# Product-key ring: the offset in two parts, the output norm on GpSimd, two rank buffers, and another order of maskers

## The chip, the cores and the metric

One core of one Trainium2 chip runs the whole kernel. The metric is device time in microseconds (us) of one execution, as the median of the runs shown. The profile and the trace come from one further execution with the hardware profiler on. Times in the trace count from the start of its span. PE is TensorE, PEld its weight loads, DVE is VectorE, ACT is ScalarE, POOL is GpSimd.

## The reference, cut to what matters

The input is 8 sequences of 512 tokens with 128 features. Six layers follow each other: a routed feed-forward, an attention, the same feed-forward again, a product-key memory, a latent attention, and the same product-key memory again. The change touches the product-key memory alone, which is computed twice:

```
h        = (x @ W_in.T) in 8 heads of 16
scores_a = h · keys_a   (64 per head)      scores_b = h · keys_b   (64 per head)
top 16 of each; all 16 x 16 sums of pairs; the best 16 sums are the chosen experts of 4096
out_head = sigmoid(h · u) * sum over the chosen of softmax(sum) * expert_v[expert]
out      = layer_norm(concat(out_head) @ W_out.T) * ln_w + ln_b          x = x + 0.5 * out
```

## The kernel before, in words

`peer_stage` computes this memory without a gather. For each token and head it needs a threshold: the score of the 16th best pair, turned into an offset. Then, for all 4096 experts, TensorE makes the sum of the two scores and the offset, the exponential of that sum is taken where the sum is not negative, everything else becomes zero, and the result is multiplied with the expert values.

**The ring.** The work of a sequence is cut in 128 slots (`SLOTS`): a slot is two heads and 128 of the 4096 experts, for 512 tokens, so a tile of 128 partitions by 1024. For slot p the engines do this:

- PE, `sums` (L1713): two bf16 matmuls into one of three pairs of PSUM banks (`DEPTH = 3`). It waits until the masker of slot p-3 has let go of the banks.
- ACT, `exponential` (L1852): the exponential of the PSUM tile into one of eight `weight` buffers in SBUF.
- The masker sets to zero what lies below the threshold. Three kinds exist. **D**: one DVE instruction (L1617) reads the sums in PSUM and the weights. **P**: two POOL instructions (L1676 makes a 0/1 mask from weight >= 1, L1679 multiplies), which need only SBUF, so that the banks are free after the exponential. **A**: ACT makes a very steep negative part of the sums (L1873, `below`), PE adds it to the sums with two more matmuls (`lower`, L1721, issued after the next slot's sums), and ACT takes the exponential after that. An A slot so costs ACT two instructions.
- PE, `mix` (L1736): for each two slots, eight matmul instructions with the expert values, accumulated over 32 chunks in one bank. It comes six slots later (`MIX_LAG`), in PE's order after `sums` and `lower`, and waits for the maskers of both slots.

`masker(p)` picks the kind from a string, by the place of the slot in its sequence: `MASKERS_BUSY` in slots 23 to 111 (`FIRST_TILE` to `LAST_TILE_END`), `MASKERS` in the others, `MASKERS_LAST` in all of the last sequence. Each engine's program is one loop over all slots (`each_slot`), with what else is to be done at fixed slot numbers. Every engine works in order; the slot numbers are the order written out by hand, and semaphores keep the engines together.

**What else runs in the slots of sequence `seq`.** For the next sequence `a`: slots 1 to 19 turn x, compute h and the split of h in bf16 parts (PE, ACT, and two POOL subtractions L1688 and L1692 at slots 11 and 17). From slot 23 on, each 21 slots, one of four tiles of 128 tokens is selected (`find_tile`): PE makes 512 scores twice (L1752), DVE finds the 16 best of each list in two rounds of eight (L1484, L1489, L1498) into `top`, POOL adds the candidate pairs into `cand` (`candidates`, L1662, seven instructions in four slots), DVE finds the best of these (L1504 to L1520) into `best`. Before the first round on the next tile DVE waits for POOL's candidates of the tile before (`cand_ready`), since there is one `top`. After the fourth tile, at slot 113 (`OFFSET`), `find_offset` makes the offsets of all four tiles on DVE, 12 small instructions (L1527 to L1556), most of them waiting for the one before. Then, at slots 115, 118, 121 and 124 (`TURN_SPLIT`), PE turns the split of a tile (L1841) and DVE copies it out of PSUM (L1644); the first `sums` of the next sequence wait for the last of these copies. At slots 116 and 120 DVE makes the moments and the layer norm of the sequence after that. For the previous sequence `b`: slots 13 to 20 turn back, project and normalise its output (`back`, `project`, `OUT_NORM`), and at slots 22, 23 and 24 DVE scales (L1575, with ln_w), shifts (L1575, with ln_b) and adds half of it to x (L1581, four instructions). ACT's copy of the next mixed group into the same buffer waits for this (`added`).

**Before the ring** there are 128 slots without a sequence to mix: the selection of sequence 0 runs alone (the prologue below). Ahead of all this stands a block of its own, with POOL alone, that fills `split` with zeros (L1465), and the barrier behind it. **After the ring** come the last mixes, the projection and the output norm of sequence 7, alone (the stage's end below).

## Time and profile before

| | us |
|---|---|
| runs of the kernel, lowest / median / highest of 3 | 5205.26 / 5216.25 / 5217.12 |
| the profiled execution: its own time | 5211.65 |
| its span in the trace | 5209.6 |
| first product-key stage, from its first to its last instruction | 1535.02 |
| second product-key stage | 1534.67 |
| busy, of the span: PE / DVE / ACT / POOL | 85% / 69% / 67% / 46% |

The two product-key stages are 59% of the span. A reader of the profile should not take the shares of busy time as they stand: they mix six layers. The page's costliest groups are those of the ring, and the view of windows tells what each engine did in a stretch of it. A busy PE is not PE at its peak, since matmuls overlap; consecutive DVE and ACT instructions overlap a little too, so that an instruction of 1.03 us can follow another after 0.90 us.

### The profile page before, as it was taken

The page shows a single profiled execution, that of the slowest core. Times are in us where ns is not written, and L with a number is a line of the kernel's source. Part 1 is how long each engine was busy: PE and PEld are TensorE (multiplying, and loading weights), DVE is VectorE, ACT ScalarE, POOL GpSimd, SP SyncE. Part 2 cuts the span into 40 slices and gives each one's busy share as a digit, 9 for nine tenths or more (in the row PEclk, how much of TensorE's full clock was granted, in tenths as well). Part 3 has the DMA queues.
Part 4 walks back from the last instruction along what each step waited for, and adds up shares of the span by engine and source line. Part 5 has one row for each costly group of instructions (what it writes and reads, how often), then busy time and mean ns, then how long its engine had stood idle before and what let it go on. Part 6 is the DMA issues. An engine that isn't in the chain of part 4 may idle for free. (4 is left out here: it accounts for less than half of the span.)

```text
span 5209.6 us, 76808 instructions
## 1 busy us (share of the span) xinstructions
PE 4407.5 (85%) x24684; PEld 1643.1 (32%) x24952; DVE 3570.4 (69%) x13030; ACT 3475.9 (67%) x5306; POOL 2416.2 (46%) x1627
## 2 busy tenths in 40 slices
PE   6889998897858888888888869999588888888887
PEld 3534444444522222222222134444222222222221
DVE  4656666665667777777777834544577777777787
ACT  2246666663319888888888713333288888888887
POOL 1144445541117558557756420000185576568564
PEclk9989999998969999999999968888699999999999
DMA  1000000000000000000000000000000000000000
GB/s 51 0 5 1 1 1 1 1 1 9 0 1 1 1 1 1 1 1 1 1 1 1 1 9 8 7 9 5 1 1 1 1 1 1 1 1 1 1 1 17
DMA packets 21102, 19.17 MB, mean 4 GB/s; under 512 B 8496, under 2 KB 16752, under 8 KB 20720
## 3 DMA queue, kind: packets, MB, share of 16 engines
q1 hardware_dynamic: 17360, 12.24, 1.0%
q8 instruction: 195, 3.19, 0.3%
q10 hardware_dynamic: 3360, 2.20, 0.1%
q14 instruction: 187, 1.53, 0.1%
HBM read 8.14 MB, written 2.10 MB: 2 GB/s over the span
## 5 line engine op out<-in xcount | busy, mean ns | idle before, releaser
L1852 ACT ACTIVATE peer_a_weight<-psum 128x1024 f32<-128x1024 f32 x1024 | 994.5, 1033 | 203.1 <-PE psum L1713 199.3
L1852 ACT ACTIVATE peer_b_weight<-psum 128x1024 f32<-128x1024 f32 x1024 | 994.6, 1034 | 202.8 <-PE psum L1713 199.0
L1617 DVE SCALAR_TENSOR_TENSOR peer_a_weight<-psum,peer_a_weight 128x1024 f32<-128x1024 f32 x595 | 714.0, 1219 | 298.1 <-ACT peer_a_weight L1852 295.8
L1617 DVE SCALAR_TENSOR_TENSOR peer_b_weight<-psum,peer_b_weight 128x1024 f32<-128x1024 f32 x595 | 713.9, 1219 | 297.9 <-ACT peer_b_weight L1852 295.7
L1713 PE MATMUL psum<-peer_b_split_t,table 128*128 128x512 bf16 x1915 | 555.6, 383 | 80.9 <-DVE peer_b_weight L1617 45.4
L1713 PE MATMUL psum<-peer_a_split_t,table 128*128 128x512 bf16 x1915 | 557.7, 385 | 77.6 <-DVE peer_a_weight L1617 42.3
L1736 PE MATMUL psum<-peer_a_weight,w_expert 128*32 128x512 f32 x4096 | 549.7, 609 | 11.7 <-ACT peer_a_mixed L1863 11.7
L1736 PE MATMUL psum<-peer_b_weight,w_expert 128*32 128x512 f32 x4096 | 548.5, 608 | 11.7 <-ACT peer_b_mixed L1863 11.7
L1676 POOL TENSOR_SCALAR peer_b_mask<-peer_b_weight 128x1024 bf16<-128x1024 f32 x170 | 473.6, 2786 | 180.4 <-ACT peer_b_weight L1852 171.4
L1676 POOL TENSOR_SCALAR peer_a_mask<-peer_a_weight 128x1024 bf16<-128x1024 f32 x170 | 473.0, 2782 | 181.1 <-ACT peer_a_weight L1852 172.1
L682 DVE CUSTOM_DVE_ANT_0 psum<-psum,w_causal_wide 128x128 f32<-128x128 f32 (+3 forms) x512 | 252.8, 494 | 308.9 <-PE psum L844 308.2
L1072 DVE CUSTOM_DVE_ANT_0 psum<-psum,w_causal_wide 128x384 f32<-128x384 f32 (+3 forms) x512 | 236.1, 524 | 320.8 <-PE psum L1149 320.5
L1239 ACT ACTIVATE lat_probs_t<-psum 128x256 f32<-128x256 f32 (+3 forms) x512 | 196.1, 437 | 374.8 <-PE psum L1168 374.8
L914 ACT ACTIVATE att_probs<-psum,att_neg_max 128x128 f32<-128x128 f32 (+3 forms) x512 | 271.6, 531 | 238.8 <-DVE att_neg_max L682 233.1
L1679 POOL TENSOR_TENSOR peer_a_weight<-peer_a_weight,peer_a_mask 128x1024 f32<-128x1024 f32 x170 | 363.5, 2138 | 14.2
L1679 POOL TENSOR_TENSOR peer_b_weight<-peer_b_weight,peer_b_mask 128x1024 f32<-128x1024 f32 x170 | 363.5, 2138 | 14.2
L1713 PEld LDWEIGHTS psum<-peer_a_split_t,table 128*128 128x128 bf16 x2048 | 156.0, 98 | 599.7 <-DVE peer_a_weight L1617 223.7
L1713 PEld LDWEIGHTS psum<-peer_b_split_t,table 128*128 128x128 bf16 x2048 | 155.6, 98 | 600.9 <-DVE peer_b_weight L1617 226.8
L1873 ACT ACTIVATE peer_b_below<-psum 128x1024 bf16<-128x1024 f32 x259 | 266.5, 1029 | 30.3 <-PE psum L1713 29.3
L1873 ACT ACTIVATE peer_a_below<-psum 128x1024 bf16<-128x1024 f32 x259 | 266.4, 1029 | 30.3 <-PE psum L1713 29.3
L1162 PE MATMUL psum<-w_att_Wv,lat_key_strips 32*128 32x512 f32 (+3 forms) x1024 | 250.7, 579 | 15.2 <-ACT lat_probs_t L1239 15.2
L663 DVE TENSOR_SCALAR att_probs<-att_probs,att_inverse 128x128 f32<-128x128 f32 (+3 forms) x512 | 243.9, 476 | 21.7
(392 smaller groups left out, 7084.9 us busy)
## 6 DMA issues: line engine op xcount, KB each, us to landing
lat_key_strips<-lat_all_key_t SPq DMA_DIRECT2D x128, 16.0 KB
out<-x_all SPq DMA_DIRECT2D x1, 2048.0 KB, 8.7
w_V<-in_V ACTq DMA_DIRECT2D x1, 512.0 KB, 9.2
w_att_Wq<-in_att_Wq ACTq DMA_DIRECT2D x1, 512.0 KB, 6.7
w_att_Wv<-in_att_Wv ACTq DMA_DIRECT2D x1, 512.0 KB, 7.7
w_K<-in_K SPq DMA_DIRECT2D x1, 512.0 KB, 7.7
w_att_Wk<-in_att_Wk SPq DMA_DIRECT2D x1, 512.0 KB, 7.5
w_att_Wo<-in_att_Wo SPq DMA_DIRECT2D x1, 512.0 KB, 8.9
```

The lines of the kernel that those rows point to most:

```text
L663: nc.vector.tensor_scalar(row, row, inverse[:, k], None, ALU.mult).then_inc(probs_ready, 1)
L682: nc.vector.tensor_tensor_reduce(scores, scores, w["causal_wide"][:, SEQ - width(s):SEQ], -1.0, -MASKED, ALU.add, ALU.min, neg_max[:, s % ...
L914: nc.scalar.activation(probs[:, s % RING, 0:width(s)], banks[SCORES[s % DEPTH]][:, 0:width(s)], ACT.Exp, bias=neg_max[:, s % RING:s % RING ...
L1072: nc.vector.tensor_tensor_reduce(made, made, w["causal_wide"][:, SEQ - (i + 1) * P:SEQ], -1.0, -MASKED, ALU.add, ALU.min, shift[:, quad % ...
L1162: nc.tensor.matmul(banks[TURNED_SCORES[v % DEPTH]][:, 0:(TILES - j) * P], key_strips[rows, seq % 2, quad % QUADS, j * P:(j + 1) * P], shif ...
L1617: nc.vector.scalar_tensor_tensor(e, pair_banks(p), 0.0, e, ALU.is_ge, ALU.mult).then_inc(dve_weight, 1)
L1676: nc.gpsimd.tensor_scalar(mask[:], e, 1.0, None, ALU.is_ge).then_inc(pool_mask, 1)
L1679: nc.gpsimd.tensor_tensor(e, e, mask[:], ALU.mult).then_inc(pool_weight, 1)
L1713: last = nc.tensor.matmul(pair_banks(p)[:, k, :], w["table"][:, h + k, c, :], split_t[:, p // SLOTS % 2, h + k, :], start=True, stop=True)
L1736: last = nc.tensor.matmul(banks[MIX_BANK][32 * k:32 * (k + 1), :], w["expert"][:, c, :], weight[:, p % RING, k % 2, :], start=(c == 0), st ...
L1852: nc.scalar.activation(weight[:, p % RING, :, :], pair_banks(p), ACT.Exp).then_inc(ready, 1)
L1873: nc.scalar.activation(below[:, nth % 2, :, :], pair_banks(p), ACT.Relu, scale=-STEEP).then_inc(below_ready, 1)
```

## The change

The three strings and the split of the slots:

```diff
-MASKERS_BUSY = "PADAPDADPADDPDAD"
+MASKERS_FRONT = "DPDDDDDPDDDDPDDD"
+MASKERS_BUSY = "PDADPDADPDADPDAD"
...
-            pattern = MASKERS_LAST if seq == SEQS - 1 else MASKERS_BUSY if busy else MASKERS
+            if at < len(MASKERS_FRONT):
+                pattern = MASKERS_FRONT
+            else:
+                pattern = MASKERS_LAST if seq == SEQS - 1 else MASKERS_BUSY if busy else MASKERS
```

`MASKERS` (`"DADDDADD"`) and `MASKERS_LAST` (`"DDPDDDDD"`) stay. In sequences 0 to 6 the 128 slots held 69 D, 37 A and 22 P; they hold 75 D, 28 A and 25 P after the change. Four of the nine A that go lie in slots 0 to 15 (which get 13 D and 3 P for 12 D and 4 A), five in slots 23 to 111, where every P stays in its place (24, 28, ... 108). In the last sequence 16 P become 17.

The offset, its slots and the moves that go with them:

```diff
-        OFFSET = LAST_TILE_END + 1
-        TURN_SPLIT = [OFFSET + 2 + 3 * t for t in range(TILES)]
-        MOMENTS, NORM = 116, 120
+        OFFSET = (LAST_TILE_END - 13, LAST_TILE_END + 1)
+        TURN_SPLIT = [OFFSET[0] + 6 + 4 * t for t in range(TILES - 1)] + [OFFSET[1] + 6]
+        MOMENTS, NORM = TURN_SPLIT[2] + 2, 125
...
-                def find_offset(a):
+                def find_offset(a, part, at):
...
+                    of = (slice(0, TILES - 1), slice(TILES - 1, TILES))[part]
...
-                    if s == OFFSET:
-                        find_offset(a)
+                    for part in range(2):
+                        if 0 <= s - OFFSET[part] < 4:
+                            find_offset(a, part, s - OFFSET[part])
...
-                                pe.wait_ge(offset_ready, a + 1)
...
+                            if t in (0, TILES - 1):
+                                pe.wait_ge(offset_ready, 2 * a + (1 if t == 0 else 2))
```

`find_offset` keeps its 12 instructions, but is called for tiles 0 to 2 in four steps (4, 3, 3 and 2 instructions) at slots 99 to 102, and for tile 3 in the same four steps at slots 113 to 116. The splits are turned at slots 105, 109, 113 and 119, the moments come at 115 and the norm at 125.

The output norm, off DVE and onto POOL; 0.5 goes into ln_w and ln_b once, by two ACT instructions ahead of the first layer:

```diff
-                    for at, op, vec in ((SCALE, ALU.mult, w["ln_w"]), (SHIFT, ALU.add, w["ln_b"])):
-                        if s == at:
...
-                            last = nc.vector.scalar_tensor_tensor(x, proj[:, t, :], 0.5, x,
...
+                    if b is not None and s == SCALE:
+                        pool.wait_ge(norm_used, b + 1)
+                        nc.gpsimd.tensor_tensor(
+                            proj, proj, w["ln_w"].unsqueeze(1).broadcast_to([P, TILES, DIM]),
+                            ALU.mult).then_inc(out_step, 1)
+                    if b is not None and s == SHIFT:
+                        pool.wait_ge(out_step, 2 * b + 1)
+                        nc.gpsimd.tensor_tensor(
+                            proj, proj, w["ln_b"].unsqueeze(1).broadcast_to([P, TILES, DIM]),
+                            ALU.add).then_inc(out_step, 1)
+                    if b is not None and s == ADD:
+                        pool.wait_ge(out_step, 2 * b + 2)
+                        x = x_all[:, b * TILES:(b + 1) * TILES, :]
+                        nc.gpsimd.tensor_tensor(x, x, proj, ALU.add).then_inc(added, 1)
```

In POOL's loop these stand behind the mask of the same slot, so the add of slot 24 comes after the P of slot 24.

Two rank buffers, and the filling of `split` without a block of its own:

```diff
-        top = sb("top", [P, LISTS, TOPK])
+        top = sb("top", [P, 2, LISTS, TOPK])
...
-                            if nth and half == 0:
-                                dve.wait_ge(cand_ready, nth)
+                            if nth >= 2 and half == 0:
+                                dve.wait_ge(cand_ready, nth - 1)
...
-        with nc.Block() as block:
-
-            @block.gpsimd
-            def _(pool):
-                nc.gpsimd.memset(split[:], 0.0)
...
                 norm.gpsimd(nc, pool, 1)
+                nc.gpsimd.memset(split[:], 0.0).then_inc(split_filled, 1)
```

ACT's first write into `split`, for sequence 0 at slot 9 of the prologue, waits for `split_filled`.

## Rows read from the trace of the kernel before

**Rows 1.** Windows, second stage: length, busy PE, PEld, DVE, ACT, POOL, granted clock, DMA.

```profile
3664.85:5199.52 1534.67, 1291.63 (x7248) 350.90 (x7382) 1177.74 (x4179) 1264.82 (x1379) 930.94 (x597) 0.97 0.00 1
```

**Rows 2.** Windows: prologue; sequence 3, slots 0-15, 16-22, 23-111, 112-127; sequence 7, slots 0-15, 23-43, 44-64.

```profile
3664.85:3751.18 86.33, 28.52 (x72) 12.30 (x74) 56.05 (x436) 4.74 (x10) 15.06 (x33) 0.52 0.00 0
4298.48:4322.78 24.30, 21.94 (x133) 8.05 (x134) 15.64 (x17) 21.95 (x29) 1.89 (x2) 1.00 0.00 1
4322.78:4332.95 10.17, 8.84 (x56) 2.68 (x56) 8.47 (x18) 10.17 (x14) 1.43 (x2) 1.00 0.01 2
4332.95:4458.04 125.09, 109.73 (x602) 27.43 (x606) 94.29 (x427) 110.74 (x119) 113.07 (x71) 1.00 0.00 1
4458.04:4481.66 23.62, 20.08 (x135) 5.92 (x136) 22.39 (x58) 18.96 (x21) 3.18 (x2) 1.00 0.00 1
5032.70:5051.70 19.00, 16.77 (x100) 3.90 (x101) 16.28 (x17) 16.23 (x18) 9.82 (x4) 1.00 0.00 0
5062.70:5089.80 27.10, 22.12 (x129) 4.42 (x132) 24.73 (x29) 20.83 (x21) 11.47 (x5) 1.00 0.00 1
5089.80:5113.30 23.50, 21.44 (x125) 4.17 (x128) 21.51 (x19) 20.49 (x21) 13.66 (x6) 1.00 0.00 1
```

**Rows 3.** Groups by line, sequence 3: busy us, mean ns | idle before, releasers.

```profile
L1617 DVE SCALAR_TENSOR_TENSOR peer_b_weight<-psum,peer_b_weight 128x1024 f32<-128x1024 f32 x69 | 83.3, 1219 | 39.1 <-ACT peer_b_weight L1852 39.0
...
L1676 POOL TENSOR_SCALAR peer_b_mask<-peer_b_weight 128x1024 bf16<-128x1024 f32 x22 | 61.3, 2785 | 11.4 <-ACT peer_b_weight L1852 10.1 <-POOL peer_b_weight L1679 1.3
L1679 POOL TENSOR_TENSOR peer_b_weight<-peer_b_weight,peer_b_mask 128x1024 f32<-128x1024 f32 x22 | 47.0, 2138 | 1.8
L1873 ACT ACTIVATE peer_b_below<-psum 128x1024 bf16<-128x1024 f32 x37 | 38.1, 1029 | 4.4 <-PE psum L1713 4.3
...
L1721 PEld LDWEIGHTS psum<-peer_b_below,w_minus_ident_bf 128*128 128x128 bf16 x74 | 5.0, 97 | 25.2 <-ACT peer_b_below L1873 23.3
...
L1688 POOL TENSOR_TENSOR peer_b_xn<-peer_b_h_tok,peer_b_split 128x512 f32<-128x512 f32 x1 | 1.2, 1162 | 27.2 <-ACT peer_b_split L1909 27.2
```

**Rows 4.** Waits of POOL, slots 24 to 113 of sequence 3: us in total, times, longest.

```profile
POOL peer_b_mask L1676 <- ACT peer_b_weight L1852: 10.1, 8, 4.3
```

**Rows 5.** Timeline (start, us, instruction [idle before]), slots 5 to 7 of sequence 3.

```profile
4306.23 0.59 PE L1721 MATMUL psum<-peer_b_below,w_minus_ident_bf 128*128 128x512 bf16 x2
...
4306.66 0.59 PE L1713 MATMUL psum<-peer_b_split_t,table 128*128 128x512 bf16 x2
...
4308.99 1.06 PE L1736 MATMUL psum<-peer_b_weight,w_expert 128*32 128x512 f32 x8 [1.73 <-ACT peer_b_mixed L1863]
```

**Rows 6.** Timeline of the prologue of the second product-key stage.

```profile
3664.85 3.51 POOL L1465 MEMSET peer_b_split<- 128x4096 bf16 x1 [169.35 <-POOLq L91]
3668.69 0.87 DVE L117 BATCH_NORM_STATS2 peer_b_stats<-x_all 128x6 f32<-128x128 f32 x4 [4.57 <-PEq L1461]
...
3695.09 1.15 DVE L1484 MAX8 peer_b_top<-psum 128x8 f32<-128x64 f32 x8 [2.00 <-POOL peer_b_cand L1662]
...
3735.65 0.17 DVE L1504 TENSOR_TENSOR peer_b_edge<-peer_b_cand 128x8 f32<-128x8 f32 x1 [1.92 <-POOL peer_b_cand L1662]
...
3743.19 0.69 DVE L1644 COPY peer_b_split_t<-psum 128x1024 bf16<-128x1024 bf16 x1 [1.15 <-PE psum L1841]
...
3751.18 1.02 ACT L1852 ACTIVATE peer_b_weight<-psum 128x1024 f32<-128x1024 f32 x1 [67.11 <-PE psum L1713]
```

**Rows 7.** Timeline of DVE, from the offset of sequence 3 to its first later idle time.

```profile
4461.99 0.22 DVE L1527 TENSOR_TENSOR peer_b_offset<-peer_b_best 128x32 f32<-128x32 f32 x1
...
4464.33 0.30 DVE L1556 TENSOR_TENSOR peer_b_split<-peer_b_offset_rest,peer_b_split 128x32 bf16<-128x32 f32 x1
...
4479.97 1.22 DVE L1617 SCALAR_TENSOR_TENSOR peer_b_weight<-psum,peer_b_weight 128x1024 f32<-128x1024 f32 x1 [0.39 <-ACT peer_b_weight L1852]
```

**Rows 8.** Timeline of the stage's end: DVE scales and shifts, then adds.

```profile
5197.17 0.69 DVE L1575 TENSOR_TENSOR peer_b_mixed<-peer_b_mixed,w_ln_w 128x512 f32<-128x512 f32 x1
...
5198.62 0.90 DVE L1581 SCALAR_TENSOR_TENSOR x_all<-peer_b_mixed,x_all 128x128 f32<-128x128 f32 x4
```

More of the change, by code:

```diff
@@ L1351, in peer_stage @@
         copies_ready = stage.sem("copies_ready")
+        split_filled = stage.sem("split_filled")
         scores_ready = stage.sem("scores_ready")
@@ L1375, in peer_stage @@
         norm_used = stage.sem("norm_used")
+        out_step = stage.sem("out_step")
         proj_ready = stage.sem("proj_ready")
@@ L1497, in find_tile @@
                             for n in lists:
-                                nc.vector.max(top[:, first + n, 8:16],
+                                nc.vector.max(top[:, nth % 2, first + n, 8:16],
                                               rest[:, first + n, :]).then_inc(top_ready, 1)
@@ new lines, in find_offset @@
+                def find_offset(a, part, at):
+                    of = (slice(0, TILES - 1), slice(TILES - 1, TILES))[part]
+                    kth, after = best[:, of, :, TOPK - 1], best[:, of, :, TOPK]
+                    if at == 0:
+                        chain.wait()
+                        if a:
+                            dve.wait_ge(split_turned, TILES * (a - 1) + (TILES - 1, TILES)[part])
+                        chain.did(nc.vector.tensor_tensor(offset[:, of, :], kth, after, ALU.add))
+                        chain.did(nc.vector.tensor_tensor(inside[:, of, :], edge[:, of, :], kth,
+                                                          ALU.is_lt))
+                        chain.did(nc.vector.scalar_tensor_tensor(scale[:, of, :], kth, -1.0,
+                                                                 best[:, of, :, 0], ALU.mult, ALU.max))
+                        chain.did(nc.vector.tensor_scalar(limit[:, of, :], best[:, of, :, 0], -1.0,
+                                                          REACH, ALU.mult, ALU.add))
+                    if at == 1:
+                        chain.wait()
+                        chain.did(nc.vector.scalar_tensor_tensor(scale[:, of, :], scale[:, of, :], -NEAR,
+                                                                 kth, ALU.mult, ALU.add))
+                        chain.wait()
+                        chain.did(nc.vector.scalar_tensor_tensor(scale[:, of, :], inside[:, of, :], FAR,
+                                                                 scale[:, of, :], ALU.mult, ALU.add))
+                        chain.wait()
+                        chain.did(nc.vector.scalar_tensor_tensor(offset[:, of, :], offset[:, of, :], 0.5,
+                                                                 scale[:, of, :], ALU.mult, ALU.max))
+                    if at == 2:
+                        chain.wait()
+                        chain.did(nc.vector.scalar_tensor_tensor(offset[:, of, :], offset[:, of, :], -1.0,
+                                                                 limit[:, of, :], ALU.mult, ALU.min))
+                        chain.wait()
+                        chain.did(nc.vector.tensor_copy(offset_slot(0)[:, of, :], offset[:, of, :]))
+                        chain.wait()
+                        chain.did(nc.vector.tensor_tensor(offset_rest[:, of, :], offset[:, of, :],
+                                                          offset_slot(0)[:, of, :], ALU.subtract))
+                    if at == 3:
+                        chain.wait()
+                        chain.did(nc.vector.tensor_copy(offset_slot(1)[:, of, :], offset_rest[:, of, :]))
+                        chain.wait()
+                        nc.vector.tensor_tensor(offset_slot(2)[:, of, :], offset_rest[:, of, :],
+                                                offset_slot(1)[:, of, :],
+                                                ALU.subtract).then_inc(offset_ready, 1)
@@ L1908, in _ @@
                                 act.wait_ge(split_turned, TILES * a)
+                            else:
+                                act.wait_ge(split_filled, 1)
                             nc.scalar.copy(slot(0), h_tok[:]).then_inc(part_ready, 1)
@@ L2035, in products @@
                     nc.scalar.activation(w["att_Wq"], w["att_Wq"], ACT.Copy, scale=HEAD_DIM ** -0.5)
+                    nc.scalar.activation(w["ln_w"], w["ln_w"], ACT.Copy, scale=0.5)
+                    nc.scalar.activation(w["ln_b"], w["ln_b"], ACT.Copy, scale=0.5)
                     keep(1, dq_uq_t[:], banks[4][:, 0:DIM])
```

54 lines of the change are left out of this document (4 added, 50 removed).

## The prediction

> **What bounds the kernel now.** I read the windows by stage first: the second product-key stage lasts 1534.67 us, with POOL busy for 930.94, DVE for 1177.74, ACT for 1264.82 [rows 1]. No engine is full over the stage, so the stage must be read in parts; I take peer_b and count everything twice, since the first stage runs the same code. Then the windows of its parts: a prologue of 86.33 us, eight sequences, an end. Sequence 3 stands for sequences 1 to 6 (183.18 us, the sum of its four parts), and its parts have different limits [rows 2]:
>
> - Slots 0 to 15, 24.30 us: PE and ACT are both busy for 21.9, DVE only for 15.64, POOL hardly at all.
> - Slots 16 to 22, 10.17 us: ACT is busy for all of it.
> - Slots 23 to 111, 125.09 us: POOL is busy for 113.07. Of its 22 masks a waiting one comes 0.16 us after the multiply before it, else at once; one P takes 2.785 + 2.138 us and two short gaps, 5.15 us in all [rows 2, 3]. POOL waited for ACT eight times, 10.1 us; 4.3 of it is the wait for the first P, so within the part it idles 5.8 us in seven waits, of which 7 times 0.16 is the gap it always has [rows 3, 4]. That leaves 4.7 us: no more can be gained here while the 22 P stay.
> - Slots 112 to 127, 23.62 us: DVE is busy for 22.39, and its first idle time after the offset is 0.39 us at 4479.97, 18 us later [rows 2, 7].
>
> The reader is to see that each part has another limit, so that each edit must be priced in the part where it falls.
>
> **The change, part by part** (negative is a gain; per stage unless said).
>
> Prologue. The memset and its barrier hold DVE from 3664.85 to 3668.69: they go, -3.84. Behind the first POOL instruction the memset's 3.51 us meet a need some 8 us later; it may disturb DVE's first norm, so I add 0.4 (bounds 0 and 1) [rows 6]. With two rank buffers the waits for candidates go: 2.00 us at each of three tile changes, of which PE's next scores, due about 1.0 us earlier, let only half be taken: -3.0 (bounds -2 and -4) [rows 6]. The offset: before, 15.5 us pass from the last tile's candidates to the first exponential. Now part 0 (about 2.6 us, as the offset of 4461.99 to 4464.63), the transposes and the copy of tile 0 (1.15 + 0.69) stand ahead of the point where DVE waits 1.92 for POOL; they overrun this wait and push that point by about 2.7. After it the first of them are gone and part 1 is spread between copies and moments: 3.8 of selection, two copies 1.4, part 1 2.4, moments 1.4, the last transposes and copy 1.8, the first sums 1.1, so 11.9. 2.7 + 11.9 - 15.5 is about -1.0 (bounds 0 and -3) [rows 6, 7]. Prologue: -7.4.
>
> Slots 0 to 15. Four A go. Each is one ACT instruction of 1.03 us and two PE matmuls that hold PE for 0.43 (4306.23 to 4306.66) [rows 3, 5]. PE and ACT being the two full engines here, 4 x 0.43 = 1.7 us goes for certain if PE sets the pace; besides, PE stands 1.73 us before the first mix of a group until ACT has copied the old one, and ACT is late there by the two instructions of the A of slot 5, so some 0.8 of this goes too [rows 5]. I take -2.4 in sequences 1 to 6 (bounds -1.2 and -4) and -1.7 in sequence 0, which has no such copy. The check from the same trace: sequence 7 does these slots in 19.00 us without A and without the preparation of a next sequence [rows 2]; that preparation adds some 3 us on PE, which gives about 22, or -2.3. The three P must not be late: each has five to six slots, some 7 us, until its mix, against 1 us of exponential and 5.15 of POOL. POOL has 3 x 5.15 + 2 x 1.16 to do in about 24 us; both subtractions stand behind a P and come up to 1 us later, where ACT needs them only slots on [rows 3]. Cost 0; if that cover is gone, see the last rival.
>
> Slots 16 to 22: ACT's work is the same, 0.
>
> Slots 23 to 111. Five A become D. PE waited 23.3 us for 37 of ACT's `below` tiles, 0.63 each, and works 0.43 [rows 3, 5], so up to 1.06 per A, 5 us, could be released; the scale, shift and add (0.69 + 0.69 + 0.90 or more) leave DVE, in front of whose masks PE waits [rows 8]. Against that, DVE takes five D of 1.22 and part 0 with the first copy, 3.3; it is busy for 94.29 of 125.09 and has the room, but masks stand behind these steps [rows 2, 3, 7]. POOL caps it: 4.7 us of idle, less the add that now stands between the first two P (1.16, as the subtraction of the same shape [rows 3]). 3.5 is the most, and nothing or a loss of 1.2 the least; I take -2.0, nearer the cap, since what is released exceeds it, in seven sequences. The two other output-norm instructions take 2.3 us of POOL where it waits 4.3 for its first P [rows 3, 4]: 0. Two rank buffers let DVE go on when POOL is late; priced with this.
>
> For this shape the trace has 1.16 us on POOL against 0.69 on DVE, a factor of 1.7, and the sum goes by 1.16 [rows 3, 8]. The Trainium skill, page "GPSIMD Engine Reference", section 4.1 "Engine selection", speaks against the move: two-input elementwise work belongs on VectorE and is about twice as slow on GpSimd. By it each of the three would take an estimated 1.4 us, and the kernel would come out about 4 us longer than by the rows.
>
> Slots 112 to 127. DVE sets the pace. Of its work one copy of four leaves (0.6 net), and a 2.6 us offset becomes one of about 2.4, as its 12 instructions cost mostly their start: -0.8 (bounds +0.5 and -2) in seven sequences [rows 2, 7]. The new steps let D masks pass between them, and PE's wait for the offset becomes short; with DVE full this is no gain of its own. The norm comes five slots later, three slots before PE needs it: 0.
>
> Sequence 7. DVE masks 7 of 8 slots. Slots 23 to 43 take 27.10 us, 44 to 64 23.50, with DVE busy for 24.73 and 21.51 [rows 2]: 3.6 us of which the scale, shift and add are most. I take -2.5 (bounds 0 and -3.6). One D becomes P, 0.
>
> Stage's end. Scale, shift and add run alone: 5197.17 to 5199.52, 2.35 us on DVE; on POOL 3 x 1.16 and two semaphores, 3.65: +1.3 (bounds +0.6 and +2) [rows 3, 8]. The two ACT instructions at the start of the kernel, on an eighth of the elements of ACT's 1.03 us row each [rows 3], cost 0.5 once (bounds 0 and 2).
>
> **The sum.** -7.4; -6 x 2.4 - 1.7 = -16.1; -14.0; -5.6; -2.5; +1.3: -44.3 per stage, -88.6 for two, +0.5: **-88**. Against the profiled execution's own 5211.65 us this is 5124 us. That execution lies 4.6 below the median of the runs shown and within their spread, so I keep the number. By the bounds, favourable and unfavourable ones all together, the change is about -165 to 0.
>
> **The rivals.**
>
> 1. The ring keeps its pace: the released PE and ACT time goes into new waits behind DVE, whose D masks stand behind selection steps, so that slots 0 to 111 gain nothing. For it: the long DVE steps, five D more. Against: slots 0 to 15, where DVE is busy for 15.64 of 24.30 [rows 2]. Left are the prologue, the tail and sequence 7: 2 x (-7.4 - 5.6 - 2.5 + 1.3) = -28, so 5184.
> 2. POOL isn't the cap, because its masks may fall further behind before PE needs them. Then nine A per sequence are worth 1.06 each, -9.5, with the tail -10.3 in seven sequences, -72: with prologue, sequence 7 and end -81 per stage, -161, so 5051. For it: PE is nowhere seen waiting for POOL in this stage. Against: POOL's masks already follow each other without idle time over much of slots 44 to 111.
> 3. The ring waits for POOL, and it gets slower. POOL's place is the mixes: a P that ends after its mix is due stops PE. With 3 P more and the norm, POOL's work in a sequence rises from 119 to about 138 us. If P of slots 7, 12, 28 and the P behind candidates were late by 1.5 to 2 us each, a sequence would lose 7 where I book a gain of 4.4, and end 2.6 up: +39 over fourteen sequences and two ends, less 15 in the prologues, so about 5236. It decides from the point where a P ends more than six slots after its exponential. The Trainium skill's twofold cost, cited above, works in this direction. The trace's spare 4.3 us before slot 24 and the seven waits speak against it [rows 4].
>
> **How the numbers follow.** A run of this kernel can tell 0.3%, 16 us, from no change. The forecast gets 0.62, rival 1 0.19, rival 2 0.12, rival 3 0.07. The forecast and rival 2 lie below by more than that wholly, rival 1 for the most part: faster 0.87. Same 0.07, from the near ends of rivals 1 and 3; slower 0.06. The range takes the forecast's own bounds of its middle terms, 5085 to 5165, and goes on to rival 1 with its uncertainty at 5190 and half way to rival 2 at 5070.
>
> **What would show it.** In the profile after: the stage's first exponential some 7 us earlier; slots 0 to 15 near 22 us with no A; slots 23 to 111 near 123 with POOL busy for all but some 5 us of them; slots 112 to 127 near 23 with DVE still full; POOL for 3.6 us at the stage's end. Wrong it would be if PE waits for POOL at its mixes, if slots 23 to 111 fall by more than 4 us, or if DVE is no longer full in the tail.

## The result, and the profile after

The changed kernel takes 5175.91 us, the median of four runs (5169.39 to 5191.85), against 5216.68 for the kernel before (four runs, too), a ratio of 0.9936 with a 95% interval of 0.9917 to 0.9955. That is 41 us faster; 88 were forecast. On a second chip, in the experiments below, the same pair took 5172.92 and 5238.68 us, a ratio of 0.9875 (0.986 to 0.989), which is 66 us. The changed kernel takes as long there as on the first chip, and the kernel before takes 22 us longer. No trace of the kernel before was taken on that chip, so what it spends them on is not known; the parts below are compared by their traces.

What the change touches is read better from the two product-key stages alone. They went from 1535.02 and 1534.67 us to 1516.38 and 1515.94, which is 37.4 of the 41. The code between and around them is the same, but the latent attention between them ran at a granted clock of 0.77 in the profiled execution after (684.58 us) and of 0.80 before (666.40 us); in a second profiled execution of the same changed kernel it took 661.23 us at 0.80. So the spans as a whole compare less well.

The windows of the changed kernel: stage; prologue; sequence 3 in slots 0 to 15, 16 to 22, 23 to 111, 112 to 127; sequence 7, slots 23 to 43; the stage's end. The columns are those of [rows 1].

```profile
3663.74:5179.68 1515.94, 1266.35 (x7123) 338.89 (x7256) 1235.29 (x4268) 1218.14 (x1316) 1066.28 (x665) 0.97 0.00 1
3663.74:3744.40 80.66, 28.50 (x72) 12.31 (x74) 60.40 (x448) 4.74 (x10) 15.05 (x33) 0.50 0.00 0
4288.07:4309.66 21.59, 20.16 (x124) 7.12 (x126) 15.97 (x16) 18.40 (x25) 14.77 (x7) 1.00 0.00 1
4309.66:4320.86 11.20, 9.30 (x58) 2.80 (x58) 9.84 (x21) 10.33 (x14) 3.25 (x3) 1.00 0.00 1
4320.86:4446.46 125.60, 108.20 (x604) 27.52 (x612) 102.44 (x442) 107.41 (x113) 118.21 (x75) 1.00 0.00 1
4446.46:4469.26 22.80, 19.20 (x118) 4.82 (x120) 20.56 (x54) 19.06 (x21) 1.48 (x2) 1.00 0.01 1
5043.06:5068.49 25.43, 23.50 (x129) 4.43 (x132) 22.74 (x22) 20.61 (x21) 14.81 (x8) 0.94 0.00 1
5162.85:5179.68 16.83, 6.25 (x48) 2.50 (x47) 6.36 (x19) 2.19 (x4) 5.67 (x5) 0.88 0.00 1
```

Held against [rows 2]: the prologue is 5.7 us shorter and slots 0 to 15 are 2.7 shorter, with ACT busy for 18.40 instead of 21.95. But slots 16 to 22 are 1.0 longer, and slots 23 to 111 did not get shorter at all: 125.60 for 125.09, with POOL busy for 5.1 us more and DVE for 8.2 more. Summed over the second stage, against the steps of the forecast (us; the parts are cut at ACT's exponentials of the slots named):

| part | before | after | change | forecast |
|---|---|---|---|---|
| prologue | 86.3 | 80.7 | -5.7 | -7.4 |
| slots 0 to 15, seven sequences | 167.6 | 149.1 | -18.5 | -16.1 |
| slots 16 to 22, seven | 71.0 | 78.9 | +7.9 | 0 |
| slots 23 to 111, seven | 874.3 | 879.3 | +5.0 | -14.0 |
| slots 112 to 127, seven | 168.6 | 161.3 | -7.3 | -5.6 |
| sequence 7 | 151.6 | 149.8 | -1.7 | -2.5 |
| stage's end | 15.3 | 16.8 | +1.6 | +1.3 |
| stage | 1534.7 | 1515.9 | -18.7 | -44.3 |

Against the forecast 25.6 us are missing per stage: 19.0 in slots 23 to 111, 7.9 in slots 16 to 22, 1.7 in the prologue and 1.1 in sequence 7 and the end, less 4.1 by which slots 0 to 15 and 112 to 127 gave more than forecast.

Two timelines show where the prologue and slots 16 to 22 lose (start, us, instruction). The prologue of the second stage after:

```profile
3666.26 3.51 POOL L1660 MEMSET peer_b_split<- 128x4096 bf16 x1
3666.35 4.08 DVE L130 TENSOR_SCALAR peer_b_xn<-x_all,peer_b_mean_var,peer_b_rstd 128x128 f32<-128x128 f32 x4 [1.12 <-POOL peer_b_rstd L142]
```

The norm's four DVE instructions take 4.08 us. The first of them starts 0.09 us behind POOL's memset and ends within 0.1 us of it, near 3669.8. The start of slot 16 of sequence 3 shows the same thing:

```profile
4308.62 2.14 POOL L1671 TENSOR_TENSOR peer_b_weight<-peer_b_weight,peer_b_mask 128x1024 f32<-128x1024 f32 x1
...
4309.72 1.07 DVE L1624 TENSOR_SCALAR peer_b_gate_exp<-peer_b_gate_exp 128x32 f32<-128x32 f32 x1
```

POOL's multiply of the P of slot 12 ends at 4310.76, and the DVE instruction on 32 elements (the `gate`) that began 1.04 us before ends at 4310.79. Before the change it took 0.17 us, with POOL idle.

Part 0 of the offset, in slots 99 to 102, runs beside POOL's masks and meets it again:

```profile
4429.66 0.95 DVE L1530 TENSOR_TENSOR peer_b_offset<-peer_b_best 128x24 f32<-128x24 f32 x1
...
4430.53 0.19 DVE L1531 TENSOR_TENSOR peer_b_inside<-peer_b_edge,peer_b_best 128x24 f32<-128x24 f32 x1
...
4432.36 2.14 POOL L1671 TENSOR_TENSOR peer_b_weight<-peer_b_weight,peer_b_mask 128x1024 f32<-128x1024 f32 x1
...
4433.52 1.02 DVE L1549 SCALAR_TENSOR_TENSOR peer_b_offset<-peer_b_offset,peer_b_limit 128x24 f32<-128x24 f32 x1
```

L1530 takes 0.95 us and L1549 takes 1.02, the latter up to the end of the multiply of 4432.36; on the 32 columns of [rows 7] the first took 0.22. In PE's list of waits for slots 100 to 111 of the changed kernel (what waited, for whom: us in all, times, longest) this line is new in its size:

```profile
PEld psum L1719 <- DVE peer_b_weight L1607: 2.9, 3, 1.4
```

PE's sums wait there 2.9 us for D masks. And the windows of the same slots, before and after, give DVE 14.88 us of work in 18.06, where it had 9.57 in 15.18:

```profile
4442.86:4458.04 15.18, 13.45 (x78) 3.13 (x78) 9.57 (x35) 14.23 (x17) 14.78 (x13) 1.00 0.01 1
4428.40:4446.46 18.06, 14.63 (x94) 4.05 (x94) 14.88 (x52) 14.38 (x15) 16.94 (x14) 1.00 0.00 0
```

**L**: the load itself, part 0 and the copies of tiles 0 to 2, moved into a stretch where PE needs DVE's masks at once. A third, **G**, was that POOL alone gates slots 23 to 100, so that any relief of POOL shortens them.

### The profile page after: what moved, and what is told of

It is laid out like the page before. It is cut to its first block and busy times, and to the rows that moved or that the text cites. A ratio compares the mean times of both kernels' runs of the same rounds, so it can differ in the third digit from the quotient of the medians.

```text
span 5190.1 us, 76390 instructions
## 1 busy us (share of the span) xinstructions
PE 4369.4 (84%) x24434; PEld 1624.3 (31%) x24700; DVE 3685.6 (71%) x13208; ACT 3383.0 (65%) x5182; POOL 2687.4 (52%) x1763
## 5 line engine op out<-in xcount | busy, mean ns | idle before, releaser
L1607 DVE SCALAR_TENSOR_TENSOR peer_b_weight<-psum,peer_b_weight 128x1024 f32<-128x1024 f32 x636 | 762.7, 1219 | 243.6 <-ACT peer_b_weight L1859 242.0
L1607 DVE SCALAR_TENSOR_TENSOR peer_a_weight<-psum,peer_a_weight 128x1024 f32<-128x1024 f32 x636 | 762.5, 1218 | 243.6 <-ACT peer_a_weight L1859 241.9
L1668 POOL TENSOR_SCALAR peer_b_mask<-peer_b_weight 128x1024 bf16<-128x1024 f32 x192 | 532.0, 2771 | 256.9 <-ACT peer_b_weight L1859 250.4
L1668 POOL TENSOR_SCALAR peer_a_mask<-peer_a_weight 128x1024 bf16<-128x1024 f32 x192 | 531.9, 2770 | 257.0 <-ACT peer_a_weight L1859 250.1
L1719 PE MATMUL psum<-peer_a_split_t,table 128*128 128x512 bf16 x1921 | 539.0, 383 | 75.9 <-DVE peer_a_weight L1607 50.9
L1719 PE MATMUL psum<-peer_b_split_t,table 128*128 128x512 bf16 x1921 | 539.7, 384 | 74.3 <-DVE peer_b_weight L1607 49.3
L1742 PE MATMUL psum<-peer_b_weight,w_expert 128*32 128x512 f32 x4096 | 547.1, 606 | 8.8 <-ACT peer_b_mixed L1870 8.8
L1742 PE MATMUL psum<-peer_a_weight,w_expert 128*32 128x512 f32 x4096 | 546.3, 606 | 8.8 <-ACT peer_a_mixed L1870 8.8
L1671 POOL TENSOR_TENSOR peer_a_weight<-peer_a_weight,peer_a_mask 128x1024 f32<-128x1024 f32 x192 | 410.7, 2139 | 16.0
L1671 POOL TENSOR_TENSOR peer_b_weight<-peer_b_weight,peer_b_mask 128x1024 f32<-128x1024 f32 x192 | 410.7, 2139 | 16.0
L845 PE MATMUL psum<-att_query_key_t 64*128 64x128 f32 (+3 forms) x1024 | 212.8, 488 | 44.1 <-ACT att_query_key_t L896 43.9
```

The costliest lines, as they stand in the source:

```text
L845: nc.tensor.matmul(banks[SCORES[(s + k) % DEPTH]][:, 0:width(s)], query_key_t[half, pair % 2, 0, i * P:(i + 1) * P], query_key_t[half, pai ...
L1607: nc.vector.scalar_tensor_tensor(e, pair_banks(p), 0.0, e, ALU.is_ge, ALU.mult).then_inc(dve_weight, 1)
L1668: nc.gpsimd.tensor_scalar(mask[:], e, 1.0, None, ALU.is_ge).then_inc(pool_mask, 1)
L1671: nc.gpsimd.tensor_tensor(e, e, mask[:], ALU.mult).then_inc(pool_weight, 1)
L1719: last = nc.tensor.matmul(pair_banks(p)[:, k, :], w["table"][:, h + k, c, :], split_t[:, p // SLOTS % 2, h + k, :], start=True, stop=True)
L1742: last = nc.tensor.matmul(banks[MIX_BANK][32 * k:32 * (k + 1), :], w["expert"][:, c, :], weight[:, p % RING, k % 2, :], start=(c == 0), st ...
```

## The experiments

Each edits the changed kernel unless said otherwise. The times of stages are those of the first and second product-key stage in the profiled execution. The kernel's times come from three chips, on which the kernel before took 5238.67, 5221.16 and 5238.68 us, and most are single runs; the edits are therefore compared by stages and parts.

**The offset in one piece** (back to slot 113, with its old turns and moments; the text of `find_offset` of before).

```diff
-        OFFSET = (LAST_TILE_END - 13, LAST_TILE_END + 1)
-        TURN_SPLIT = [OFFSET[0] + 6 + 4 * t for t in range(TILES - 1)] + [OFFSET[1] + 6]
-        MOMENTS, NORM = TURN_SPLIT[2] + 2, 125
+        OFFSET = LAST_TILE_END + 1
+        TURN_SPLIT = [OFFSET + 2 + 3 * t for t in range(TILES)]
+        MOMENTS, NORM = 116, 120
```

> The changed kernel with the offset back in one piece at slot 113, and the turns, moments and norm at their old slots. Measured by the two product-key stages (1516.4 and 1516.0 us in the changed kernel) and by the slots of sequence 3. Rival L (DVE simply has too much to do before slot 112): the same sign in slots 100 to 111, but what is taken away there comes back in 112 to 127, and the stage stays within 5 us. Rival B (the new order of maskers lengthens slots 100 to 111): nothing changes there.

Measured: stages of 1509.6 and 1508.6, 7 us faster each; kernel 5159.79 us. The windows of sequence 3, slots 23 to 111, 100 to 111 and 112 to 127, and then PE's wait for the masks in slots 100 to 111:

```profile
4292.98:4416.23 123.25, 107.08 (x588) 26.60 (x596) 97.90 (x427) 107.42 (x114) 116.52 (x75) 1.00 0.00 1
4400.50:4416.23 15.73, 13.52 (x78) 3.13 (x78) 10.37 (x37) 14.38 (x16) 15.25 (x14) 1.00 0.00 0
4416.23:4440.63 24.40, 21.27 (x134) 6.18 (x136) 22.54 (x56) 18.99 (x20) 3.09 (x2) 0.93 0.00 1
```

```profile
PEld psum L1713 <- DVE peer_b_weight L1602: 0.9, 1, 0.9
```

Slots 100 to 111 fall from 18.06 to 15.73, with DVE's work there from 14.88 to 10.37 and PE's wait from 2.9 to 0.9. Over the stage, slots 23 to 111 give 16.4 us back, the tail takes 6.3 and the prologue 1.9. Splitting the offset helped where it was meant to help, by 8.2 us, and cost twice as much where it was put. The 7 us per stage lie between what S and L had each expected, so this run does not decide between the two; the third reading in the expectation, that the order of maskers alone lengthens slots 100 to 111, falls.

**The output norm back on DVE.** (The scale by 0.5 of ln_w and ln_b goes back too.)

```diff
+                    for at, op, vec in ((SCALE, ALU.mult, w["ln_w"]), (SHIFT, ALU.add, w["ln_b"])):
...
-                    if b is not None and s == SCALE:
-                        pool.wait_ge(norm_used, b + 1)
```

> The changed kernel with scale, shift and add back on DVE. If GpSimd's queue sets the pace of slots 24 to 100 (theory G), the P of slot 28 starts 0.6 to 1.2 us earlier after that of slot 24, and slots 24 to 111 get 0.5 to 1.2 us shorter. If the relief of DVE was what shortened slots 23 to 43 (30.4 to 28.9 us), these get 1 to 1.5 us longer. Sequence 7 gets 1.8 us longer in slots 23 to 43, the end of each stage 1.6 us shorter.

Measured: stages of 1530.6 and 1532.8, 14 to 17 us slower; kernel 5207.7 us. Windows of sequence 3, slots 23 to 111 and 112 to 127:

```profile
4326.84:4454.18 127.34, 108.27 (x604) 27.52 (x612) 105.05 (x448) 107.42 (x113) 114.86 (x72) 1.00 0.00 1
4454.18:4478.55 24.37, 20.76 (x118) 5.29 (x120) 20.65 (x54) 19.06 (x21) 1.47 (x2) 0.93 0.00 1
```

Slots 23 to 111 grow by 1.7 us in each of six sequences (10.4 in the second stage), slots 23 to 43 of sequence 7 go back from 25.4 to 27.1, and the end saves 1.3. Sequence 7 as a whole is 1.5 us longer, so together this is 10.5 of 16.8; the rest is in the tails, at a granted clock of 0.93, which the section on the hardware takes up. Moving the norm was a gain of 1.7 us in each sequence that has a previous one to normalise. G does not show: the P of slot 28 starts 6.2 us after that of slot 24 with and without the move.

**The old maskers in slots 0 to 15.**

```diff
-            if at < len(MASKERS_FRONT):
-                pattern = MASKERS_FRONT
-            else:
-                pattern = MASKERS_LAST if seq == SEQS - 1 else MASKERS_BUSY if busy else MASKERS
+            pattern = MASKERS_LAST if seq == SEQS - 1 else MASKERS_BUSY if busy else MASKERS
```

> The changed kernel with the old maskers DADDDADD in slots 0 to 15. Slots 0 to 15 go from 21.6 back to about 24.3 us. Theory S says that the P of slot 12 holds up the gate instruction of slot 14 (1.17 us instead of 0.17): without it slots 16 to 22 go from 11.2 back to 10.2, so a sequence gets about 1.7 us longer and a stage 10 to 13. If slots 16 to 22 were longer for another reason (ACT's work falling there now), they stay at 11.2 and a stage gets about 20 us longer.

Measured: 1533.0 and 1532.2, 16.3 to 16.6 slower; kernel 5226.43 us. Windows of sequence 3, slots 0 to 15 and 16 to 22:

```profile
4312.91:4337.34 24.43, 22.06 (x134) 8.08 (x136) 15.63 (x17) 21.93 (x28) 1.88 (x2) 1.00 0.00 1
4337.34:4347.52 10.18, 8.85 (x57) 2.67 (x56) 8.46 (x18) 10.18 (x15) 1.44 (x2) 1.00 0.00 0
```

Both go back to the values of [rows 2]: 19.6 us are lost in seven fronts and 7.9 won in slots 16 to 22. The remaining 4.5 us of the second stage are mostly in the tails, at a lower granted clock, and at its end. The front's string brings both the gain and the new loss.

**The old order of the maskers in slots 23 to 111.**

```diff
-MASKERS_BUSY = "PDADPDADPDADPDAD"
+MASKERS_BUSY = "PADAPDADPADDPDAD"
```

> The changed kernel with the old order PADAPDADPADDPDAD in slots 23 to 111 (five A more, five D less per sequence). Theory G (GpSimd's 22 masks set the pace of these slots): the start of the P of slot 96 after that of slot 24 stays within 0.7 us of the changed kernel's 100.4, although ACT and PE have more to do. If the A that went are what shortened slots 24 to 96 (102.3 to 100.4 us), it goes to 102 or more. Slots 100 to 111 may get shorter in both, as DVE has fewer masks there.

Measured: 1510.4 and 1513.2, 3 to 6 us faster than the changed kernel; kernel 5190.13 us. Slots 23 to 111 of sequence 3:

```profile
4320.92:4445.61 124.69, 110.43 (x614) 28.58 (x622) 96.48 (x436) 110.47 (x119) 118.11 (x75) 1.00 0.00 1
```

The five A that became D are worth less than nothing: 0.9 us a sequence is lost with them. Slots 23 to 99 are 0.2 us shorter with the new order (107.5 for 107.7) and slots 100 to 111 are 1.1 longer (18.06 for 16.99), although both orders have three A there. The P of slot 96 starts 100.2 us after that of slot 24 with the old order, 100.4 with the new one, as G expects; the run with fewer P below tests G directly.

**The memset after the first norm.**

```diff
+                pool.wait_ge(xn_ready, 1)
                 nc.gpsimd.memset(split[:], 0.0).then_inc(split_filled, 1)
```

> The changed kernel, but GpSimd fills split with zeros only after DVE's first layer norm (it waits for xn_ready). Theory S: in the changed kernel this norm's first two instructions take 3.3 to 3.5 us while the fill runs (0.34 us without), so they fall to 0.34 and the prologue from 80.7 to about 77.7 us in each stage; nothing else moves. Rival: the prologue's shortfall (5.6 us gained where 7.4 were forecast) lies in the offset's steps; then it stays at 80.7 or gets longer, as ACT waits for the fill.

Measured: the prologue falls from 80.66 to 77.83 us in both stages; stages 1512.6 and 1509.6; kernel 5167.52 us. Timeline of the prologue:

```profile
3648.39 1.11 DVE L130 TENSOR_SCALAR peer_b_xn<-x_all,peer_b_mean_var,peer_b_rstd 128x128 f32<-128x128 f32 x4 [1.12 <-POOL peer_b_rstd L142]
...
3649.56 3.51 POOL L1661 MEMSET peer_b_split<- 128x4096 bf16 x1 [1.21 <-DVE peer_b_xn L130]
```

The same four norms take 1.11 us instead of 4.08, and the 2.97 between them is the prologue's 2.83 but for 0.14. S holds for this place.

**D instead of P in slot 12.**

```diff
-MASKERS_FRONT = "DPDDDDDPDDDDPDDD"
+MASKERS_FRONT = "DPDDDDDPDDDDDDDD"
```

> The changed kernel with D instead of P in slot 12. Theory S: the gate instruction of slot 14 falls from 1.17 to 0.17 us and slots 16 to 22 from 11.2 to about 10.2 us; slots 0 to 15 within 0.5 us; each stage 6 to 7 us shorter. Rival (slots 16 to 22 are longer because ACT's work moved there): no change.

Measured: slots 16 to 22 fall from 11.20 to 10.52 us (10.17 before the change), slots 0 to 15 stay at 21.58; stages 1512.3 and 1512.3; kernel 5165.29 us. The `gate` of sequence 3, in its timeline:

```profile
4286.33 0.17 DVE L1624 TENSOR_SCALAR peer_b_gate_exp<-peer_b_gate_exp 128x32 f32<-128x32 f32 x1
```

It is back at 0.17 us, and 5.2 of the 7.9 us per stage come back with it. The stages gain only 4, not the expected 6 to 7. The other 0.3 to 0.6 us per sequence in slots 16 to 22 stay unexplained.

**No P in slots 100 and 104**, so that part 0 meets no POOL mask.

```diff
+            if seq < SEQS - 1 and at in (100, 104):
+                return "D"
```

> The changed kernel with D instead of P in slots 100 and 104 of sequences 0 to 6, so that GpSimd rests while DVE makes the offset of tiles 0 to 2, and DVE gets two masks of 1.22 us more. Theory S: the first and eighth offset instructions fall to 0.2 us, and slots 100 to 111 get 1 to 2 us shorter in spite of the two masks. Rival L (DVE is overloaded there): they get 1 to 2 us longer.

Measured: stages of 1512.8 and 1512.6, kernel 5172.42 us; slots 100 to 111 of sequence 3 go from 18.06 to 17.86 only. Part 0 in DVE's timeline, and PE's wait for the masks:

```profile
4413.16 0.19 DVE L1532 TENSOR_TENSOR peer_b_offset<-peer_b_best 128x24 f32<-128x24 f32 x1
...
4417.67 0.17 DVE L1551 SCALAR_TENSOR_TENSOR peer_b_offset<-peer_b_offset,peer_b_limit 128x24 f32<-128x24 f32 x1
```

```profile
PEld psum L1721 <- DVE peer_b_weight L1609: 5.0, 4, 1.8
```

The two long instructions fall to 0.19 and 0.17 us, 1.6 us less, as S has it. But DVE has two masks of 1.22 us more, and PE waits 5.0 us for it instead of 2.9: nearly all is taken back. Neither expectation came, and neither theory stands alone here. Some of the 2.3 us that the split costs is S, and what L says fits as well: PE waits for whatever stands in front of DVE's masks. How the 2.3 divides between them is not shown.

**One P in four less in slots 23 to 111.**

```diff
-MASKERS_BUSY = "PDADPDADPDADPDAD"
+MASKERS_BUSY = "PDADPDADPDADDDAD"
```

> The changed kernel with every fourth P of slots 23 to 111 replaced by D (PDADPDADPDADDDAD: 16 P instead of 22). Theory G (GpSimd's queue sets the pace of slots 24 to 100): slots 23 to 100 get 4 to 10 us shorter per sequence, until DVE or PE sets the pace. Rival (DVE's masks behind the selection steps set the pace): they get longer, as DVE has 6 masks more.

Measured: stages of 1523.4 and 1522.7, 7 us slower; kernel 5193.59 us. Slots 23 to 111 of sequence 3:

```profile
4318.38:4444.55 126.17, 108.86 (x604) 27.09 (x612) 107.54 (x445) 107.81 (x114) 89.25 (x63) 1.00 0.00 1
```

POOL is busy for 89.25 instead of 118.21 us and the stretch is still 0.6 us longer: DVE has 107.54 of work. G falls: POOL alone does not set the pace. The run relieves POOL only by loading DVE, so it does not show what a relief of POOL at no cost to DVE would give. What POOL gives up here, DVE lacks the room for.

**One rank buffer's wait** in the changed kernel.

```diff
-                            if nth >= 2 and half == 0:
-                                dve.wait_ge(cand_ready, nth - 1)
+                            if nth and half == 0:
+                                dve.wait_ge(cand_ready, nth)
```

> The changed kernel with the wait for the candidates of the tile before put back, as with one rank buffer (the selection of a tile may not start before POOL has made the candidates of the tile before). The prediction priced the second buffer at 3.0 us per prologue (bounds 2 and 4): prologue from 80.7 to 83.7. In the ring it booked nothing of its own: slots 23 to 111 as they are (125.7 us in sequence 3, from 28.9 + 29.4 + 30.5 + 18.8 + 18.1) if POOL is in time with its candidates. If the second buffer is what lets DVE go on behind a late POOL, slots 44 to 111 grow by 1 us or more and each stage by 7 us or more beyond the prologue's 3.

Measured: prologue 83.70 us, 3.04 longer; stages 1522.5 and 1520.9; kernel 5180.11 us. DVE's waits in the prologue:

```profile
DVE peer_b_top L1484 <- POOL peer_b_cand L1653: 6.0, 3, 2.0
DVE peer_b_top L1484 <- PE psum L1758: 2.6, 2, 1.6
```

Three waits of 2.0 us return and cost half of what they last. The wait also costs 0.25 us a sequence in slots 23 to 111, which is what the second buffer is worth there.

**What the findings give together**: the offset in one piece, the old order in slots 23 to 111, the late memset and D in slot 12, all four of the diffs above.

> The changed kernel with four edits put together: the offset in one piece at its old slots, the old order of the maskers in the selection's slots, the fill of split after the first norm, and D instead of P in slot 12. If the four findings are independent, each stage loses 7 us by the offset, 3 us by the fill, 4 us by slot 12 and 0 to 3 us by the order against the changed kernel's 1516: stages of 1499 to 1502 us, prologue near 79.7, slots 16 to 22 near 10.2, slots 100 to 111 near 15.3, kernel near 5144 us (ratio to the kernel before about 0.986). If the POOL chain from slot 36 on or a full DVE gives it back at the next limit, the stages stay near the 1509 of the run with the offset alone whole, and the kernel above 5155 us.

Beside it, the changed kernel without any edit:

> The changed kernel itself, unedited, timed beside the combined version on the same chip: stages of 1516 us as before, ratio to the kernel before 0.992 to 0.996. It gives the direct comparison: the combined version should be about 30 us (0.6%) faster than this one if the findings add up, under 15 us if they don't.

Measured on one chip: 5138.63 us for the combined version, a ratio to the kernel before of 0.9822 (0.9801 to 0.9843); 5172.92 for the changed kernel, 0.9875 (0.986 to 0.989). The combined version is 34 us faster, and the intervals do not touch. Its stages take 1497.7 and 1495.4 us against 1514.7 and 1515.8. Windows of the combined version: stage, prologue, and the four parts of sequence 3:

```profile
3627.18:5122.58 1495.40, 1277.95 (x7193) 345.07 (x7326) 1170.89 (x4145) 1238.93 (x1351) 1026.02 (x649) 0.97 0.00 1
3627.18:3706.72 79.54, 28.52 (x72) 12.31 (x74) 56.03 (x436) 4.73 (x10) 15.04 (x33) 0.50 0.00 1
4241.21:4262.79 21.58, 20.00 (x123) 7.08 (x124) 16.85 (x17) 18.39 (x24) 11.68 (x6) 1.00 0.00 1
4262.79:4273.32 10.53, 9.32 (x58) 2.71 (x58) 9.17 (x21) 10.33 (x15) 1.46 (x2) 1.00 0.00 0
4273.32:4396.19 122.87, 109.37 (x598) 27.57 (x606) 91.72 (x421) 110.47 (x118) 116.34 (x74) 1.00 0.00 1
4396.19:4419.77 23.58, 20.06 (x135) 5.91 (x136) 22.37 (x58) 18.94 (x21) 3.17 (x2) 1.00 0.00 1
```

The slots 23 to 111 are now 2.2 us shorter than in [rows 2], the first version in which this part gains, and 14.2 us shorter over the stage. By parts the pieces add, but for the order, which gives 6.4 us a stage alone and 2.7 here. The prologue loses the split's 1.9 us and wins 2.8 by the late memset.

**The combined version with the new order in slots 23 to 111** (`MASKERS_BUSY` as in the change).

> The combined version with the changed kernel's own order of maskers (PDADPDADPDADPDAD) in the selection's slots, everything else as in the combined version. If the order is worth nothing by itself, as the run with the old order showed for P of slot 96 (100.2 against 100.4 us after P of slot 24), the stages are within 2 us of the combined version. If the gain of 3 to 6 us a stage from the old order holds also with the offset in one piece, the stages are 3 to 6 us longer than the combined version's.

Measured: 1499.7 and 1499.5, 2 and 4 us longer; kernel 5137.44 us in its profiled execution, 5134.78 for the combined version's. Slots 23 to 111 of sequence 3:

```profile
4273.13:4396.38 123.25, 107.09 (x588) 26.59 (x596) 97.88 (x427) 107.42 (x113) 116.43 (x75) 1.00 0.00 1
```

The order costs 0.4 us a sequence, 2.7 in the second stage. The remainder of the 4.1 us is 1.1 at the stage's end, at a granted clock of 0.68 for 0.88, and 0.3 in the tails. With the offset whole the order matters less than half as much as it did beside part 0.

## Why the prediction was off

The direction came as forecast, and so did the gains of slots 0 to 15, the tail and sequence 7, roughly; half of the whole gain was missing, and it is missing at three steps.

**Slots 23 to 111, booked at -2.0 a sequence, came at +0.7.** The step took three edits as one term under the cap that POOL's idle time set. The experiments price them apart: the norm's move is worth -1.7 in six of the seven sequences, the five D for A cost 0.4 to 0.9, and part 0 with its turns costs 2.3 (measured each by itself; over seven sequences they add up to 0.5 to 1.1 us more than the 0.7). Read as steps from one run to the next they close: per stage, -14.2 from the kernel before to the combined version, +2.7 for the new order, +0.1 for the memset and the P of slot 12, +16.4 for splitting the offset, together +5.0. So the -14.0 of the forecast is nearly what this part gives without two of the three edits that were booked for it; that the numbers agree is luck.

Two of its terms failed. The five A were to release up to 5 us. PE's waits for ACT's exponentials before `sums` did fall, from 16.3 to 4.7 us in slots 23 to 111 of sequence 3, but the waits for `below` rose with five A fewer (before, after):

```profile
PEld psum L1721 <- ACT peer_b_below L1873: 20.0, 24, 1.2
PEld psum L1727 <- ACT peer_b_below L1880: 24.1, 22, 1.2
```

With the old order put back they are 19.4 us, so the order makes the difference; why is open. The other term is part 0, which was given DVE's room and no cost. The step had named the weak point (DVE "has the room, but masks stand behind these steps") and then let the average over 125 us stand for slots 100 to 111, where DVE's 9.57 us of 15.18 became 14.88 of 18.06. Its bound of 1.2 us on the side of a loss was wide enough for the sum, but the loss was not what was taken. And the cap was read from POOL alone: in slots 23 to 111 of the changed kernel PE's and DVE's waits name no instruction of POOL, and with fewer P the stretch does not get shorter.

**Slots 16 to 22, booked at 0, came at +1.0** (and +1.7 in sequence 0). "ACT's work is the same" was true. What was not looked at is what the front's P do to DVE: the P of slot 12 ends in slot 16 and holds the `gate`, and DVE's masks stand behind that. The rival that priced the P of the front asked only whether its mix would come in time. The run without that P gives back 5.2 of the 7.9 us.

**The prologue's 0.4 us for a disturbed norm, with bounds of 0 and 1, is 2.8 us.** The memset does not slow the norm by a part; it holds the first two of the four until it has ended (3.50 and 3.31 us for 0.34). Without that, the prologue's other terms agree: the second rank buffer measures 3.04 us (forecast 3.0), the offset 1.9 (forecast 1.0, at most 3).

Behind these: slots 0 to 15 gave 2.7 us a sequence (forecast 2.4) and 2.2 in sequence 0 (1.7). The tail gave 7.3 a stage (5.6), sequence 7 gave 1.7 (2.5), the end cost 1.6 (1.3). In the groups of sequence 3 after (busy us, mean ns | idle before), the norm's steps on POOL take 1.28 us, not 1.16:

```profile
L1687 POOL TENSOR_TENSOR x_all<-x_all,peer_b_mixed 128x512 f32<-128x512 f32 x1 | 1.3, 1287 | 0.0
...
L1676 POOL TENSOR_TENSOR peer_b_mixed<-peer_b_mixed,w_ln_w 128x512 f32<-128x512 f32 x1 | 1.3, 1277 | 1.5 <-DVE peer_b_mixed L130 1.5
```

On DVE such a step took 0.69 [rows 8]: a factor of 1.86, near the two of the Trainium skill's page "GPSIMD Engine Reference", section 4.1 "Engine selection"; the trace agrees with the page's price. The move pays all the same: the scale and the shift fall into POOL's idle time before its first P.

Of the rivals none came as priced. Rival 1 gives the nearest time (5184), in part by luck: slots 0 to 111, where it has no gain, gave 5.6 us a stage, but as 18.5 gained in slots 0 to 15 and 12.9 lost behind them. Its mechanism, masks behind DVE's other steps, is what part 0 costs in slots 100 to 111. Rival 2 put the gain at 161 us; no wait of PE on POOL was found, as it said, but the gain did not follow. For rival 3, PE's mixes (L1742) show waits for DVE of 11.0 us in sequence 3 and none for POOL, so the P of the front are in time. POOL's wait for its first P in slots 24 to 113 is gone, as the norm filled it; the longest wait left is 0.9 us [rows 4]:

```profile
POOL peer_b_mask L1668 <- ACT peer_b_weight L1859: 4.3, 9, 0.9
```

## What to carry to other kernels

Price a moved step in the dozen slots where it lands, not in the average of the stage: an engine that is 75% busy over 125 us can have masks queued behind other instructions in the twelve slots that matter.
## What the runs showed of the hardware

**VectorE held by GpSimd.** In three places an elementwise instruction of DVE that reads and writes SBUF alone lasted until POOL's running instruction ended: from 0.17 to 1.07 us for the `gate` beside a multiply, 0.17 to 1.02 for L1549, and 0.34 to 3.50 for a norm beside a memset of 3.51. D masks, which read the sums from PSUM and one operand from SBUF, keep their 1.22 us beside the same multiplies, and MAX8 (L1498, L1508) its 0.2. The Trainium skill's page "Advanced Engine Details and Errata", section "VectorE Performance Modes", says that VectorE's second SBUF port is shared with GpSimd, and that GpSimd's instructions and VectorE's two-port ones block each other; "GPSIMD Engine Reference", section 1 "Specifications", names the instructions concerned as those in a two-port mode or with two SBUF inputs. The trace agrees for the multiply and the memset, in these numbers. Beside POOL's mask instruction (L1668) it is less plain: L1530 began 0.15 us after one and took 0.95 us of its 2.77, and L1531 behind it, also with two SBUF inputs, took 0.19 with the mask still running. Why is open.

**TensorE's clock in the tail.** In some sequences the granted clock falls behind the turn of the splits. In the changed kernel's sequence 4, first a step of PE's timeline, then windows of 2 us:

```profile
4638.33 0.60 PE L1719 MATMUL psum<-peer_b_split_t,table 128*128 128x512 bf16 x2 [2.02 <-DVE peer_b_weight L1607]
```

```profile
4635.50:4637.50 2.00, 0.81 (x4) 0.20 (x2) 1.86 (x12) 1.58 (x2) 0.81 (x1) 1.00 0.00 0
4637.50:4639.50 2.00, 1.17 (x10) 0.27 (x10) 1.97 (x4) 0.89 (x2) 0.23 (x1) 1.00 0.00 0
4639.50:4641.50 2.00, 2.00 (x14) 1.13 (x11) 1.68 (x3) 0.49 (x1) 0.00 (x0) 0.55 0.03 8
4641.50:4643.50 2.00, 1.78 (x10) 0.35 (x9) 0.90 (x2) 1.61 (x2) 0.00 (x0) 0.60 0.00 0
4643.50:4645.50 2.00, 2.00 (x14) 0.66 (x14) 0.68 (x1) 1.35 (x3) 0.00 (x0) 1.00 0.00 0
```

PE stood for 2.02 us. In the two windows from 4639.50 on the granted clock is 0.55 and 0.60, so the engine ran at its lower level of 1.2 GHz for most of them; ahead of them and behind them it is 1.00, 2.4 GHz. Sequence 3 has the same hole, 2.01 us, and no fall. A fall lengthens that tail by 1.6 us in the changed kernel (24.4 for 22.8) and by 0.9 in the kernel before (24.5 for 23.6). The second stage has four of them before and two after, the run with the norm on DVE six, and the one with the late memset none: at 1.6 us each that is 0 to 10 us of a stage's time that follow no edit, and the prices above are therefore read by parts. The tail's own gain, without falls, is 0.8 us a sequence (23.6 to 22.8), as forecast, in sequences 0 to 5. What decides whether a hole is followed by a fall was not found.
